# Layer normalisation of a block moved to the next block's last tile, block-end waits moved to their users

## The edit

The normalisation of block b is issued on ScalarE after tile 15 of block b+1, where it was issued after tile 11. The waits at a block's end are taken out: the one for the store goes ahead of the row sums of the next epilogue, which overwrite the stored buffer, the one for the normalisation ahead of the next add, and the one for the count ahead of the first fold of the block after the next. The loop over pairs of blocks is written out.

```diff
--- before.py
+++ after.py
@@ -193,7 +193,7 @@
         PAIRS = (NIB - 2) // 2
 
         AT_EVACUATE, AT_TURN, AT_COUNT, AT_ADD, AT_SUM, AT_SQUARE, AT_NORM = (
-            (3, 3, 5, 6, 7, 9, 11) if NT >= 16 else (1, 2, 2, 3, 3, 4, 5))
+            (3, 3, 5, 6, 7, 9, NT - 1) if NT >= 16 else (1, 2, 2, 3, 3, 4, 5))
 
 
         def fixed(b, value):
@@ -202,11 +202,8 @@
 
         def run_blocks(engine, block_steps):
 
-            block_steps(0, 0)
-            with engine.Fori(0, PAIRS) as n:
-                block_steps(2 * n + 1, 1)
-                block_steps(2 * n + 2, 0)
-            block_steps(NIB - 1, 1)
+            for b in range(NIB):
+                block_steps(b, b % 2)
 
 
 
@@ -215,6 +212,9 @@
 
         def add_x(dve, e, groups, loads):
             dve.wait_ge(feat_turned, e + 1)
+
+            if not fixed(e, 0):
+                dve.wait_ge(normed, e)
             dve.wait_ge(x_loaded, 16 * loads)
             nc.vector.tensor_tensor(
                 y_sb[:, 0:groups, :], turned[:, :, :].rearrange("p a (k d) -> p (a k) d", d=D)[:, 0:groups, :],
@@ -222,6 +222,9 @@
 
         def sum_rows(act, e, groups):
             act.wait_ge(added, e + 1)
+
+            if not fixed(e, 0):
+                act.wait_ge(stored, 16 * e)
             for k in range(groups):
                 last = nc.scalar.activation(norm_sb[:, k, :], y_sb[:, k, :], ACT.Identity,
                                             accum_out=row_sum[:, k:k + 1])
@@ -382,7 +385,6 @@
                 if not first:
 
                     act.wait_ge(feat_turned, b)
-                    act.wait_ge(stored, 16 * b)
 
             for dst, src in ((wg_sb[:, :], w_gcn), (bias[:, 0:1], b_proj), (bias[:, 1:2], b_gcn),
                              (ident[:, :], identity)):
@@ -404,6 +406,7 @@
                 act.dma_start(out_rows[last_b, :, half(a), :], norm_sb[:, half(a), :]).then_inc(half_stored[a], 16)
             for a in range(BANKS):
                 act.wait_ge(half_stored[a], 16)
+            act.wait_ge(stored, 16 * EPILOGUES)
 
             act.wait_ge(flag_ready, 1)
             with act.If(act.value_load(select_flag[0:1, 0:1], min_val=0, max_val=1) > 0):
@@ -445,6 +448,9 @@
                 if later or t > 1:
 
                     dve.wait_ge(folded, n)
+                if t == 1 and b > 1:
+
+                    dve.wait_ge(counted, b - 1)
                 nc.vector.tensor_tensor(pair_sum[:, :, :], tiles[:, :, 0, :], tiles[:, :, 1, :],
                                         ALU.add).then_inc(paired, 2)
                 dve.wait_ge(paired, 2 * (n + 1))
@@ -477,16 +483,13 @@
                         fold_tiles(b - 1, NT - 1, 1 - parity, True)
                     if not first and t == AT_ADD:
                         add_x(dve, b - 1, GROUPS, b)
-                if not first:
-
-                    dve.wait_ge(normed, b)
-                    dve.wait_ge(counted, b)
 
             last_b = NIB - 1
             run_blocks(dve, block_steps)
             fold_tiles(last_b, NT - 1, 1, True)
 
             dve.wait_ge(x_loaded, 16 * NIB)
+            dve.wait_ge(normed, EPILOGUES)
             for a in range(BANKS):
                 dve.wait_ge(half_turned, a + 1)
                 nc.vector.tensor_tensor(y_sb[:, half(a), :], turned[:, a, :].rearrange("p (k d) -> p k d", d=D),
```

## The program it belongs to

```python
sim = jnp.tanh(adj * simlar)              # simlar is adj: tanh(adj^2)
filt = sim * (adj > 0).astype(sim.dtype)
vals, idx = jax.lax.top_k(filt, T)        # T = 350
...
h2 = jnp.tanh(h @ W_proj + b_proj)        # h is x, 8192 x 128
feat = jax.nn.relu(new_adj @ (h2 @ W_gcn) + b_gcn)
...
x = _layernorm(x + feat, axis=-1)         # adj is 8192 x 8192 f32
```

## Baseline

| what | value |
|---|---|
| time, median of 3 | 999.64 us (998.24 to 1000.22) |
| span of the profiled execution | 998.1 us |
| TensorE matmul busy | 941.1 us (94%), 2401 matmuls |
| VectorE busy | 869.4 us (87%) |
| ScalarE busy | 833.5 us (84%) |
| GpSimd busy | 150.3 us (15%) |
| aggregation matmuls (L607) | 2048, 601 ns each, 38.8 us idle before them |
| HBM traffic | 281 MB, 282 GB/s over the span |

### Its profile

How to read it: one execution, slowest core, us unless ns; L and a number is a source line. 1 busy time by engine, 2 the same in 40 slices (tenths; PEclk the granted TensorE clock), 3 DMA queues, 4 the chain that set the end, 5 groups by cost and what they waited for, 6 DMA issues and landing times.

```text
span 998.1 us, 7342 instructions
## 1 busy us (share of the span) xinstructions
PE 941.1 (94%) x2401; PEld 427.1 (43%) x2401; DVE 869.4 (87%) x412; ACT 833.5 (84%) x537; POOL 150.3 (15%) x94
## 2 busy tenths in 40 slices
PE   8999999997999979999899979999799997999985
PEld 5544444443444434443344434444344443444432
DVE  1599999995999959999599987999599995999945
ACT  5898988978799697996989969898789969899690
POOL 0000000061000700016000340005200070000701
PEclk9999999998999989999899999999899998999988
DMA  9997978886787857889578894888768795887200
GB/s 344 427 414 280 343 288 326 301 319 227 298 313 282 329 207 297 336 301 336 207 281 316 314 345 169 336 301 315 267 250 335 265 347 199 320 319 285 107 12 22
DMA packets 38132, 281.48 MB, mean 282 GB/s; under 512 B 2912, under 2 KB 19680, under 8 KB 21728
## 3 DMA queue, kind: packets, MB, share of 16 engines
q1 hardware_dynamic: 29200, 276.90, 73.2%
q10 hardware_dynamic: 8912, 4.33, 1.5%
HBM read 277.02 MB, written 4.19 MB: 282 GB/s over the span
## 4 chain that ended last, share of the span: by engine, by line
ACT 44%; issue 19%; DVE 15%; POOL 14%; PE 6%; ACTq 1%; DMA 0%; DVEq 0%; POOLq 0%; SPq 0%
ACT ring L351 21%; ACT ring L354 18%; DVE ring L434 7%; POOL rstd L255 4%; DVE pair_sum L448 4%; PE accT L607 3%; POOL rstd L265 3%; ACT norm_sb L240 2%; ACT norm_sb L233 2%; DVE ring L432 2%; PE turned L585 2%; POOL newton L263 2%; POOL newton L261 2%; POOL var L253 2%; PE accT L594 1%
## 5 line engine op out<-in xcount | busy, mean ns | idle before, releaser
L607 PE MATMUL accT<-ring,v_sb 128*128 128x512 f32 x2048 | 899.4, 601 | 38.8 <-ACT ring L354 38.8
L607 PEld LDWEIGHTS accT<-ring,v_sb 128*128 128x128 f32 x2048 | 393.2, 193 | 532.8 <-issue 487.2
L354 ACT ACTIVATE ring<-ring 128x4096 f32<-128x4096 f32 x128 | 461.6, 3618 | 54.5 <-DVE ring L434 51.9
L448 DVE TENSOR_TENSOR pair_sum<-ring 128x4096 bf16<-128x4096 f32 x64 | 282.8, 4419 | 79.8 <-issue 69.7
L351 ACT ACTIVATE ring<-ring 128x4096 f32<-128x4096 f32 x80 | 288.4, 3605 | 5.8 <-ACT norm_sb L240 4.6
L434 DVE SCALAR_TENSOR_TENSOR ring<-ring 128x4096 f32<-128x4096 f32 x48 | 212.1, 4419 | 17.5 <-DMA ring<-adj_tiles 17.5
L432 DVE TENSOR_SCALAR ring<-ring 128x4096 f32<-128x4096 f32 x80 | 181.7, 2288 | 8.4 <-DMA ring<-adj_tiles 8.4
L271 POOL TENSOR_TENSOR neg_mean<-row_sum,pool_const 128x8 f32<-128x8 f32 x7 | 7.9, 1133 | 695.4 <-ACT norm_sb L226 695.4
L454 DVE TENSOR_TENSOR four_sum<-pair_sum 128x2048 bf16<-128x2048 bf16 x64 | 78.4, 1225 | 2.2
L240 ACT ACTIVATE norm_sb<-y_sb,shift,rstd 128x128 f32<-128x128 f32 x56 | 22.3, 481 | 64.2 <-POOL shift L277 64.2
L466 DVE TENSOR_TENSOR marks<-marks,mark 128x2048 bf16<-128x2048 bf16 x56 | 68.6, 1225 | 1.9
(11 more groups left out here) (35 smaller groups left out, 147.3 us busy)
## 6 DMA issues: line engine op xcount, KB each, us to landing
ring<-adj_tiles SPq DMA_DIRECT2D x128, 2048.0 KB, 7.8
v_sb<-xT SPq DMA_DIRECT2D x16, 256.0 KB, 10.5
x_sb<-x SPq DMA_DIRECT2D x8, 512.0 KB, 8.4
out<-norm_sb ACTq DMA_DIRECT2D x7, 512.0 KB, 5.0
out<-norm_sb ACTq DMA_DIRECT2D x2, 256.0 KB, 2.3
wg_sb<-w_gcn ACTq DMA_DIRECT2D x1, 64.0 KB, 2.2
wp_sb<-w_proj SPq DMA_DIRECT2D x1, 64.0 KB, 2.1
ident<-identity ACTq DMA_DIRECT2D x1, 64.0 KB, 5.6
```

What stands on the lines that cost most here:

```text
L354: nc.scalar.activation(ring[:, t % R, :, :], ring[:, t % R, :, :], ACT.Tanh).then_inc(filtered, 1)
L448: nc.vector.tensor_tensor(pair_sum[:, :, :], tiles[:, :, 0, :], tiles[:, :, 1, :], ALU.add).then_inc(paired, 2)
L607: last = nc.tensor.matmul(accT[:, parity, a, :], v_sb[:, t, c * D:(c + 1) * D], ring[:, t % R, c, a * BANK:(a + 1) * BANK], start=(t == 0 ...
```

## A guess before measuring

TensorE was taken to bound the kernel from first tile to last; without 5.95 us pause and 2.0 us restart a block falls from 119.2 to 111.3 us, seven give 55.6 us: 944 us, range 940 to 957.

## Timing with the edit

Faster: a run takes 5.6% less time than it did.

The changed kernel takes 942.91 us (median of 4 runs, 942.05 to 944.08) against 998.94 us of the kernel before in the same comparison: ratio 0.9435, 95% interval 0.9422 to 0.9449, 56 us less. The profiled execution spans 941.7 us, where it was 998.1.

A forecast was written before the change was run, and what follows sets the result against it.

The forecast's parts named there:

- the stand: ScalarE at the normalisation after tile 11: 9.19 us a block waiting for GpSimd's shift, gone at the last tile.
- The sum: TensorE's block: 119.2 - 5.95 - 2.0 = 111.3 us, 7.9 less, and seven of them give 55.6 us.
- 5.95 us of pause: TensorE's wait on ScalarE's tanh in the block from 239.25 to 358.47, claimed to go in each of seven blocks.
- 2.0 us of restart: TensorE's 128 matmuls after a pause: 56.98 us busy against 55.0 undisturbed, for the lower granted clock.
- the block that was read: TensorE from 239.25 to 358.47: 119.2 us, of it 5.95 pause, taken for all seven.
- the next limit: VectorE from one pause to the next: 119.2 less 9.88 is 109.3 us, 2 us below TensorE's 111.3.
- 2 us of slack: VectorE's 109.3 us a block against TensorE's 111.3: enough to keep a lead over a ring of eight slots.
- new waits: Small waits of VectorE on turned features or tiles that could leak through, so the range is longer upwards.
- The strongest other outcome: Stall moves to the block border, VectorE loses its 2 us, TensorE pauses as before: 1003 us; chance of slower 0.02.
- The code of eight written-out blocks: New code fetched for eight unrolled blocks, counted within the 1003 us of the stall moving to the block border.

## Review

### Why the prediction was right

The forecast was 944 us, between 940 and 957; measured were 942.91. Its reasons, one by one.

**The cause.** It said that ScalarE, in program order, stood 9.19 us a block at the normalisation for a shift that GpSimd finished 20 us after the squares, and that the later place would remove the stand. This is shown from both sides. With the normalisation two tiles later and nothing else changed the kernel took 942.18 us against 998.80; with it left in its place and five operations of Newton refinement left out of GpSimd's chain, so that the shift came in time, it took 943.02 us against 999.91. Undoing the move while keeping the rest of the change gave 999.09 us against 998.80. **The main cause of the 56 us is ScalarE's stand for GpSimd's shift after tile 11, seven times 9.2 us, behind which the tanh of the next tiles, VectorE's fold and TensorE's matmuls all waited.** The moved waits and the written-out blocks have no part in it that these runs show. The Trainium skill, "Trainium Architecture — The Big Picture", section "Inside one NeuronCore", says that each engine has its own instruction stream and that semaphores tie them together; the trace agrees: on ScalarE's one stream tiles stood behind an epilogue that they don't depend on.

**The sum.** It took seven times 5.95 us of pause and 2.0 us of restart from TensorE, 55.6 us. The two terms were each off and made up for one another: the pauses were 38.8 us together (5.5 each, not 5.95), and the restart at the lower clock 17.3 us (899.4 less 882.1 us busy), 2.5 each, not 2.0. It had read both terms from one block; the stretches of 128 matmuls after later pauses grew from 56.98 to 57.63 us. TensorE in the kernel before, at its fifth and sixth pause:

```profile
716.02 57.52 PE L607 MATMUL accT<-ring,v_sb 128*128 128x512 f32 x128 [5.50 <-ACT ring L354]
...
835.27 57.63 PE L607 MATMUL accT<-ring,v_sb 128*128 128x512 f32 x128 [5.44 <-ACT ring L354]
```

That the sum held all the same is not luck. From pause to pause is 835.27 - 716.02 = 119.25 us here and 119.2 in the block that was read: whatever the split between pause and restart, the two fill the same difference between this round and TensorE's 111.2 us of work. Why the round stays the same the prediction didn't say; the next paragraph does.

**What bounds the kernel.** Here the account was incomplete. It named TensorE as the bound from the first tile to the last, and VectorE as the next limit. In the kernel before the pace was set by VectorE's round, 109.3 us of work and 9.9 us of waiting behind ScalarE, 119.2 us a block; TensorE, with 111.2 us of work, was kept waiting. That sum alone proves nothing, as the 109.3 was found by taking the wait from the round. Two other kernels test it, and fit the rule that a block takes the longer of TensorE's 111.2 us and VectorE's 109.3 us with its waits: with the normalisation after tile 12 alone changed it gives 109.3 + 2.7 = 112.0, and TensorE's block measured 112.0; with it after tile 15 and the block-end waits kept it gives 109.3 + 4.3 = 113.6, and VectorE's round measured 113.7, TensorE's block 113.4 on the mean of five (113.0 the last). By this rule 1.9 us of the 9.9 were taken up by VectorE's slack against TensorE, and the other 8.0 were each block's loss, 119.2 - 111.2; seven of them are the 56 us. TensorE is the bound only since the change, and VectorE has about 2 us to spare.

**The moved waits.** It said that they release things finished long before, and that was so at their new places: in the changed kernel neither ScalarE's row sums nor VectorE's add waits on them. It did not say what they are there for. Left at the block's end with the normalisation after the last tile, they are no longer free: ScalarE stood 7.2 to 9.7 us for the store and VectorE 4.3 to 4.7 us for the normalisation at each of six block ends, and the kernel took 954.12 us with the loop and 951.61 us written out. That is 11 and 9 us above the changed kernel, lost if only the place had been changed. With the normalisation after tile 13 they cost nothing. No run moves the waits after tile 15 and keeps the loop, and none moves one wait alone, so the shares of the single waits stay open.

**VectorE's slack and the other side.** It reckoned that 2 us of slack would do, with a longer range upwards for new waits. One came, 16.2 us in seven waits of the add for the turned features, 2.6 us at most. It cost nothing: VectorE was far enough ahead to be held back, and TensorE's wait for filtered tiles was 0.0. The strongest other outcome, a stall that moves to the block's border, happened only with the block-end waits kept, and then for a fifth of the gain. The code of eight written-out blocks, which it also priced, shows no cost: with the loop as the only difference the written-out kernel was 2.5 us the faster (951.61 against 954.12).

### What to carry to other kernels

When an engine stands in program order for a slow result of another, look how much of its own work could come first, and move the consumer only as far as the producer's time asks: here two tiles, 14 us of ScalarE's work against a stand of 9.2, gave all of it (942.18 us), one tile all but 3.5 us (945.68), and going to the last tile cost 9 to 11 us unless the waits at the block's end were moved as well. Price a stall by the rounds: for each engine add its work in a block and its waits behind the stalled engine; the longest round is the block's time, and a stall is free only up to the slack that its engine's round has against the longest. In the kernels run here this gave the block's time to within 0.4 us. A wait at a block's end is free only as long as what it waits for was issued well before it; when that moves, look at the wait again.

### What was not expected of the hardware

The store of 512 KB landed a median of 5.0 us after its issue in the kernel before and 9.2 us in the changed one. The issue views of both, before and then after (size, median us to landing):

```profile
out<-norm_sb ACTq DMA_DIRECT2D x7, 512.0 KB, 5.0
```

```profile
out<-norm_sb ACTq DMA_DIRECT2D x7, 512.0 KB, 9.2
```

These are medians of seven stores that differ widely, 3.2 to 13.0 us before and 4.8 to 12.9 after. Steady tile loads beside it don't explain this alone: with the normalisation after tile 13 the loads run just as steadily (no pause of TensorE) and the median is 5.6 us; after tile 12 it is 11.0, after tile 15 with the waits kept 8.5, and after tile 11 with GpSimd's chain shortened 8.3. What sets it, perhaps which tile load it meets, stays open. It matters only where a wait stands right behind the store.

Written-out blocks gave 2.5 us where VectorE's round was the longer, with the normalisation after tile 15 and the block-end waits kept. In the fold the gap from the second sum's start to the mark's is 1.34 us in the kernel before, with the loop (first two rows), and 1.26 in the changed one, without it (last two):

```profile
250.91 1.23 DVE L454 TENSOR_TENSOR four_sum<-pair_sum 128x2048 bf16<-128x2048 bf16 x1
252.25 0.69 DVE L464 TENSOR_SCALAR mark<-four_sum 128x2048 bf16<-128x2048 bf16 x1
...
253.60 1.22 DVE L460 TENSOR_TENSOR four_sum<-pair_sum 128x2048 bf16<-128x2048 bf16 x1
254.86 0.69 DVE L470 TENSOR_SCALAR mark<-four_sum 128x2048 bf16<-128x2048 bf16 x1
```

Seven such folds (the eighth of a block has 1.26 with the loop too) in six looped blocks are 42 x 0.08 = 3.4 us of VectorE, an estimate from these rows. VectorE's rounds bear it out: 109.3 us of work with the loop, 108.7 written out. Where TensorE's round is the longer nothing of it is seen: 942.18 us with the loop and the normalisation after tile 13, 942.91 written out with it after tile 15.

The shorter pauses of TensorE did not all cost a restart. In the looped kernel with the normalisation after tile 15 and the block-end waits kept, the granted clock over the 4 us behind a pause of 2.26 us was 0.65; behind those of 1.98, 1.28 and 1.23 us it was 1.00.
